# Eight products of constants per attention slot on TensorE

### What does this kernel compute?

```python
x = x + xattn(layernorm(x), ctx, ctx, Wq, bq, Wk, bk, Wv, bv, Wo, bo)
#   scores = q @ k.T / sqrt(8); attn = softmax(scores); (attn @ v) @ Wo.T + bo
x = x + ffn(layernorm(x), router_w, router_b, w1, b1, w2, b2)
#   top1 = argmax(softmax(x @ router_w + router_b))
#   for the token's expert e: a, g = split(x @ w1[e] + b1[e]); y = (a * sigmoid(g)) @ w2[e] + b2[e]
```

### Which lines change?

A function `busy` is added to PE's `slot_fn`. It multiplies a constant of ones, 128 x 64, with the constant of ones, 128 x 128, repeated three times (384 columns, bf16), into a part of PSUM bank 7 that nothing reads. It stands at eight places of each slot, first slots and last slots too, and waits for no semaphore; nothing else is changed.

```diff
+                def busy():
+                    t.matmul(bank[7][64:128, S:4 * S], ones_bf[:, 0:64], ones_bf[:, :].unsqueeze(1).to_broadcast([128, 3, S]),
+                             start=True, stop=True)
+
+                busy()
                 if nxt:
                     scores_for_max(0)
+                busy()
                 if now:
                     scores_T(0)
+                busy()
                 if prev:
                     back_to_queries()
+                busy()
                 if nxt:
                     scores_for_max(1)
+                busy()
                 if now:
                     times_v(0)
+                busy()
                 if nxt:
                     wait(pe, maxT_ok, 2 * b + 2)
                     transpose_max(0)
...
                 if now:
                     scores_T(1)
+                busy()
                 if prev2:
                     if nxt:
                         pe.wait_ge(maxT_ok, 2 * b + 3)
...
                     t.matmul(bank[6][:, 0:D], attT[:, :], wo_sb[:, :], start=True, stop=True).then_inc(wo_mm, 1)
+                busy()
                 if now:
                     times_v(1)
```

### Where does the old version spend its time?

The page is one execution under the profiler, slowest core; times in us unless marked ns, Lnnn a source line. Parts: engine busy times, 40 slices in busy tenths (PEclk is TensorE's granted clock), DMA queues, the critical chain, the costliest instruction groups (busy, mean ns, idle before and its releaser), DMA issues.

```text
span 311.2 us, 6743 instructions
## 1 busy us (share of the span) xinstructions
PE 212.9 (68%) x1769; PEld 143.4 (46%) x1769; DVE 186.2 (60%) x595; ACT 118.1 (38%) x258; POOL 135.5 (44%) x372
## 2 busy tenths in 40 slices
PE   0096711187886867888678788410889898999981
PEld 0085600154554545565455555310356565656561
DVE  6949996157556676755576672450375555656550
ACT  2057720144444435444353444220153334444330
POOL 1544340001102654546356475662235655556652
PEclk9999975556557575555775755555699999999998
DMA  6696799217445465343656514203101212111000
GB/s 183 201 319 176 158 346 257 82 43 196 106 118 97 164 140 169 96 114 124 119 170 136 170 38 173 98 18 98 54 29 51 57 49 72 53 47 46 23 6 0
DMA packets 32535, 35.74 MB, mean 115 GB/s; under 512 B 2931, under 2 KB 27380, under 8 KB 32512
## 3 DMA queue, kind: packets, MB, share of 16 engines
q1 hardware_dynamic: 30192, 30.92, 36.7%
q0 software_dynamic: 1504, 3.17, 3.4%
q10 hardware_dynamic: 816, 1.39, 1.6%
HBM read 22.77 MB, written 12.95 MB: 115 GB/s over the span
## 4 chain that ended last, share of the span: by engine, by line
PE 34%; DMA 18%; issue 14%; DVE 14%; POOL 7%; DVEq 4%; SPq 4%; ACT 3%; POOLq 2%; ACTq 0%
DMA qk<-qk_stacked 13%; PE scores L956 8%; PE bank L966 6%; PE scoresT L956 6%; PE bank L974 4%; SPq L378 3%; DVE rowmax L671 3%; PE bank L854 3%; DMA qk_stacked<-b_sb 2%; DVEq L734 2%; PE scores L833 2%; DVE w_sb L663 1%; PE bank L921 1%; PE bank L918 1%; POOL tile_rows L466 1%
## 5 line engine op out<-in xcount | busy, mean ns | idle before, releaser
L671 DVE TENSOR_REDUCE rowmax<-scores 128x8 f32<-128x1024 f32 x32 | 39.0, 1220 | 30.3 <-PE scores L833 30.3
L561 ACT ACTIVATE probsT<-scoresT 128x1024 f32<-128x1024 f32 x32 | 32.7, 1023 | 25.7 <-PE scoresT L843 25.4
L854 PE MATMUL bank<-probsT,vpad 128*32 128x128 f32 x512 | 33.1, 406 | 1.9 <-ACT probsT L561 1.8
L514 POOL TENSOR_TENSOR base<-got,b_sb 128x128 f32<-128x128 f32 x23 | 17.0, 740 | 36.1 <-DVE final L786 35.4
L475 POOL TENSOR_TENSOR var<-mv,eps 128x1 f32<-128x1 f32 x16 | 3.1, 193 | 65.8 <-DVE mv L701 65.8
L567 ACT COPY maxT<-bank 24x128 bf16<-24x128 bf16 x32 | 8.1, 254 | 59.7 <-PE bank L882 59.7
L956 PE MATMUL scores<-w_sb,gotT 128*128 x48 | 25.5, 657 | 5.6 <-issue 4.8
L843 PE MATMUL scoresT<-qk 51*128 51x128 bf16 x256 | 18.6, 291 | 12.6 <-DMA qk<-maxT 12.5
L966 PEld LDWEIGHTS bank<-w_sb,ctx_all 128*128 128x128 f32 x184 | 22.4, 192 | 8.3 <-issue 8.3
L778 DVE TENSOR_TENSOR gate<-scores,b_sb 128x512 f32<-128x512 f32 x12 | 8.3, 692 | 29.4 <-PE scores L956 29.4
L833 PE MATMUL scores<-qk 48*128 48x128 bf16 x256 | 19.0, 298 | 10.0 <-DVE rowmax L671 5.1
(11 more groups left out here) (178 smaller groups left out, 485.7 us busy)
## 6 DMA issues: line engine op xcount, KB each, us to landing
qk<-qk_stacked SPq DMA_DIRECT2D x16, 384.0 KB, 6.6
b_sb<-b SPq DMA_DIRECT2D x9, 512.0 KB, 5.4
w_sb<-w SPq DMA_DIRECT2D x8, 512.0 KB, 3.5
qk_stacked<-w_sb SPq DMA_DIRECT2D x4, 768.0 KB, 7.7
qk_stacked<-b_sb SPq DMA_DIRECT2D x4, 768.0 KB, 7.7
tile_rows<-empty SPq DMA_DIRECT2D x1, 2967.0 KB, 11.4
got<-tile_rows SPq DMA_DIRECT2D x23, 129.0 KB, 2.1
w_sb<-w SPq DMA_DIRECT2D x8, 256.0 KB, 3.8
```

The lines of the kernel that those rows point to most:

```text
L514: g.tensor_tensor(base[q][:, :], got[q][:, 0:D], b2_sb[:, bass.ds(e * D, D)], ALU.add).then_inc(base_ok, 1)
L561: a.activation(probsT[g][:, :, :, :].rearrange("k h j q -> k (h j q)"), scoresT[:, :, :].rearrange("k h q -> k (h q)"), ACT.Exp, scale=flo ...
L671: v.tensor_reduce(rowmax[w][:, :].rearrange("t (h i) -> t h i", h=2)[:, :, QUAD * g:QUAD * (g + 1)], scores[:, :, :].rearrange("t h (j k) ...
L854: last = t.matmul(bank[4][32 * j:32 * j + 32, f * S:(f + 1) * S], vpad[u][:, 4 * f + j, :], probsT[g][:, h, j, :], start=True, stop=True)
```

### How long did it take before?

| | |
|---|---|
| time, median of 3 runs | 311.23 us (310.42 to 312.84) |
| the profiled execution: its own time, its span | 312.95 us, 311.2 us |
| PE busy, matmuls | 212.9 us (68%) x1769 |
| DVE busy | 186.2 us (60%) |
| ACT busy | 118.1 us (38%) |
| POOL busy | 135.5 us (44%) |
| chain that ended last, by engine | PE 34%, DMA 18%, issue 14%, DVE 14% |
| 80 to 95 us (slots): PE busy, granted clock | 12.70 of 15 us, 0.56 |
| 240 to 311 us (experts): PE busy, granted clock | 59.71 of 71 us, 0.98 |

### What was predicted before the run?

A chain across pairs of slots, one slot plus a DMA per pair, sets the pace; 0.9 plus 0.2 less 0.15, some 0.95 us a pair, gives 6.6 us over seven pairs, less clock relapses: 305.0 us, range 299 to 314.

### What happened to the run time?

New time over old: 1.051, so slower.

The kernel with the eight products takes 331.04 us (325.42 to 335.55, four runs) where the one without takes 311.37 us: 1.051 times as long, 95% interval 1.043 to 1.059. It became slower by 5%.

What follows compares the result with a forecast made beforehand.

Steps and rivals of the forecast that it cites:

- a clock that rises and mostly stays up: In the attention slots: eight more products fill a slot's TensorE work at half clock, so the grant rises from 0.50.
- The price of a product: Each added product of 384 columns: about 0.15 us at full clock, 0.23 us at half, from 0.40 us per 1024 columns.
- Those before the x2 transpose fall into a wait: Products ahead of that transpose fall into DVE's 1.03 us wait and the DMA wait; only the last is fully on chain.
- the one that was followed by a rise: Stretch from 144 to 148 us of the kernel before: some 4 us without a gap, then the grant went to 1.00.
- the expected gain: Per pair of slots: 3.03 us of TensorE work shrinks about 0.9, first scores 0.2, less 0.15: some 0.95 us.
- The rival: Clock stays mostly at 1.2 GHz; 1.8 us a slot exceeds the waits by about 1 us: 319 us; chance of slower 0.23.

### Why was the prediction wrong?

The prediction was 305 us, by a clock that rises and mostly stays up. The kernel takes 331 us.

**The main cause.** Six of the eight products stand where TensorE had little to wait for, and each takes about half a microsecond of TensorE at half clock. Of 21.0 us that TensorE waited between 75 and 185 us of the kernel before, 16.2 us lay at the other two places: in front of DVE's normalized row and of the load of q and k. With these six alone, the two that stand in front of the longest waits left out, the kernel took 332.0 us beside 311.9 us without any: the whole loss. With two of the six taken in beside the two in front of the waits, four in all, it took 1.017 times the time of before (1.009 to 1.026). With two in front of the wait for DVE's normalized row and none elsewhere it took 0.9955 times the time of before (0.990 to 1.001). TensorE, which shared the chain that ends last with a DMA and DVE, now makes up most of it: 34% before, 57% after, the products its largest line. The products write the PSUM bank from which ACT copies meanwhile, but its copies of the transposed maxima took 254 ns before and after, so this isn't where the time went.

**The price of a product was mis-sized.** The prediction took 0.23 us for 384 columns at half clock, from eight products of 128 columns that take 0.61 us together. Those eight work on two separate halves of the rows of the array (partitions from 0 and from 64) and run side by side, so their 1024 columns are no measure for a product that fills all 128 rows: at the 0.83 ns that a column of the products cost, they would take 0.85 us. On the chain one product takes 0.46 us at 1.2 GHz. Over five of them, from the first scores of a slot to its second transposed scores, the way grew from 3.65 to 6.18 us, 0.51 us each. With 8 columns in place of 384 it took 4.62 us: 0.19 us for the mere insertion, 0.31 us for the columns. The prediction had no term for the insertion. With these short products at all eight places the kernel still took 1.030 times the time of before (1.022 to 1.038); its clock was lower too, 0.50 in place of 0.58 over 75 to 185 us, so that this loss is not the insertion's alone. The Trainium skill, page "TensorE: Matmul & The Clock Gate", section "Part 3: Packing small matmuls — row/col tiling", states that a load of weights overlaps running products only where they use other row groups, and page "TensorEngine Tiling (Array Packing)", section "Tiling Modes", that a change of the tiling mode drains the engine. The trace agrees that a product beside groups of other shapes costs more than its columns, 0.19 us for 8; no run here tells the two reasons apart, and none has a product with 128 columns of weights, as the transpose of the normalized row behind it has.

**"Those before the x2 transpose fall into a wait".** This step took seven products as absorbed by one wait of 1.03 us, for the row that DVE normalizes (its transpose is the x2 transpose), and by the wait for the load. Seven products are longer than the wait. In the slots compared here DVE was done with the row 5.1 us after the slot's first scores before and 5.6 us after, a little later because its own scores came later; but TensorE, which had stood waiting for the row, now came to it only 7.2 us after them. The wait for DVE was gone, and what the products took beyond it was lost. At half clock a slot with all eight ran 11.23 us (from its first scores at 127.48 us to the next at 138.71 us) with 0.20 us of waiting left in it. In the kernel before, one ran 8.24 us with a wait of 0.93 us. So eight products brought 3.0 + 0.7 = 3.7 us of TensorE, 0.47 us each, and filled 0.7 us of waiting.

**The clock rose, but little.** The prediction expected the grant to go to full speed once the slot had no gaps, and to mostly stay. The mean grant between 75 and 185 us went from 0.58 to 0.64. With the products TensorE was recorded busy without a gap from 94 to 104 us at 0.50. The kernel before already had such a stretch (us, busy us of PE, PEld, DVE, ACT, POOL, granted clock, DMA share, GB/s):

```profile
124.00:126.00 2.00, 2.00 (x23) 1.42 (x24) 0.36 (x2) 0.00 (x0) 1.01 (x6) 0.50 0.15 56
126.00:128.00 2.00, 2.00 (x23) 1.47 (x24) 1.39 (x3) 1.92 (x4) 1.12 (x1) 0.50 0.04 10
```

It was followed by two more microseconds at 0.50. The prediction passed it over for the one that was followed by a rise. In the profiled runs two products in one wait gave 0.67, six elsewhere 0.66, four 0.74: the clock doesn't follow their number, and all eight weren't needed for what they gave.

**What full clock is worth.** The mechanism of the expected gain is there: at full clock the last product and the product with v behind it took 0.28 + 0.57 us on the chain, against 0.46 + 1.01 us at half. It does not carry far. With two products in the wait and none elsewhere, at a mean grant of 0.67, loads of 7.0 to 7.15 us stand on the chain again, and by the interval the gain is at most one per cent.

**The rival.** The way to a slower kernel that the prediction named, 319 us by a clock at 1.2 GHz, had the right sign and kind. With a price of 0.47 in place of 0.23 us, eight products are 3.7 in place of 1.8 us a slot. Twelve slots from the middle took 1.38 us longer each. The idle time of TensorE in them fell from 21.8 to 8.2 us, 1.1 us a slot; that the rest of the difference is owed to their higher clock fits the grant, but no run separates it.

What stays open is why the clock stays at 0.50 in some stretches that are recorded without a gap and not in others, and how much of the time that the products added the higher clock gave back.

### What carries over to other kernels?

Work that only keeps an engine busy is free only where that engine really idles, and only up to the length of that wait: here two products in front of the longest wait cost nothing, while eight brought 3.7 us into a slot and filled 0.7 us of waiting. Price an inserted product from one of its own shape that stands alone, and count its insertion besides its columns: products that run side by side on parts of the array show a price far too low. Before building on a change of clock, look for stretches of the trace that meet the supposed condition without showing the change.

### What did the hardware show that was not expected?

With products of 8 columns between the groups the clock stayed at 0.50 over all of 75 to 185 us, where the same kernel without them had 0.58, although TensorE was recorded busy for 103.44 in place of 87.95 us. With eight columns at seven of the places and two products of 384 columns in the wait it was busy for 108.19 of 110 us and stayed at 0.50. Over the whole kernel all eight runs of these two kernels showed a grant of 0.692 to 0.703, the kernel before 0.718 to 0.756. A high busy share in the profile did not mean a high clock.
